# Attention probabilities transposed by DMA instead of by TensorE, in a fused attention and feed-forward layer

### Which function is being tuned?

```python
# x: [8, 2048, 1024] f32; 16 heads of 64; window of 250 positions
xn = layernorm(x)
q, k, v = split(xn @ in_proj_w.T)          # q and k are then rotated (rope)
attn = softmax(where(mask, q @ k.T * 64 ** -0.5, lowest))
s = (attn @ v) @ out_proj_w.T
h = concat([xn, -xn])                      # W: +1 or -1 from booleans
h = 2 * relu(s0 * (h @ W0))                # 2048 -> 4096
h = 2 * relu(s1 * (h @ W1))                # 4096 -> 4096
g = silu(s2 * (h @ W2))                    # 4096 -> 1024
out = x + s * g
```

### What does the change do?

The transposes on TensorE and the copies of ScalarE go. In their place ScalarE, right after it has scaled its half of the probabilities of step p and VectorE's half is done, issues a DMA transpose from the buffer of P to the buffer of PT (two in the steps of the first block that have fewer key tiles). The product with V, and the exponentials that write the same P buffer two steps later, wait for that DMA. PSUM bank 6 is no longer used for this.

```diff
+    s_pt = [sem(f"dma_probT{i}") for i in range(2)]
...
+    def transposed(n):
+
+        count = sum(2 if first_col(m // 32, m % 4) else 1 for m in range(n % 2, n + 1, 2))
+        return s_pt[n % 2], 16 * count
...
-            def prob_transposes(b, p):
-                n = 32 * b + p
-                f = first_col(b, p % 4)
-                e.wait_ge(a_p, n + 1)
-                e.wait_ge(v_p, n + 1)
-                if n:
-                    e.wait_ge(a_pt, n)
-                wait_bank(6)
-                for hh in range(2):
-                    for o in range(f, 384, 128):
-                        ins = e.transpose(ps[6][:].bitcast(F16)[:, hh * 384 + o:hh * 384 + o + 128],
-                                          Pb[n % 2][:, hh * 384 + o:hh * 384 + o + 128], ident[:])
-                ins.then_inc(p_pt, 1)
-
             def attend(b, p):
                 c, i = divmod(p, 4)
                 n = 32 * b + p
                 f = first_col(b, i)
-                e.wait_ge(a_pt, n + 1)
+                e.wait_ge(*transposed(n))
...
-                        if first == 1 and p:
-                            prob_transposes(b, p - 1)
                         if first == 2 and p >= 2:
                             attend(b, p - 2)
...
                 if n >= 2:
-                    e.wait_ge(p_pt, n - 1)
+                    e.wait_ge(*transposed(n - 2))
                 for hh in range(2):
                     e.wait_ge(v_ttr, 2 * n + hh + 1)
...
-            def pt_evict(b, p):
+            def prob_transpose(b, p):
+
                 n = 32 * b + p
                 f = first_col(b, p % 4)
-                e.wait_ge(p_pt, n + 1)
+                e.wait_ge(a_p, n + 1)
+                e.wait_ge(v_p, n + 1)
                 if n >= 2:
                     e.wait_ge(p_av, n - 1)
-                src = ps[6][:].bitcast(F16)[:, 0:768].rearrange("p (h n) -> p h n", h=2)[:, :, f:384]
-                dst = PTb[n % 2][:].rearrange("p (h n) -> p h n", h=2)[:, :, f:384]
-                e.copy(dst, src).then_inc(a_pt, 1)
+                for c0, c1 in ((f, 384), (384 + f, 768)) if f else ((0, 768),):
+                    e.dma_start_transpose(PTb[n % 2][:, c0:c1].rearrange("p (k q) -> p k q", q=128),
+                                          Pb[n % 2][:, c0:c1]).then_inc(s_pt[n % 2], 16)
...
-                    if p:
-                        pt_evict(b, p - 1)
-                        if p >= 5 and p % 4 == 1:
-                            av_evict(b, p // 4 - 1)
+                    if p >= 5 and p % 4 == 1:
+                        av_evict(b, p // 4 - 1)
                     normalise(b, p)
+                    prob_transpose(b, p)
```

More of the change, by code:

```diff
@@ L149, in build_nc @@
     p_sc = sem("pe_scores")
-    p_pt = sem("pe_probT")
     p_av = sem("pe_av")
@@ L156, in build_nc @@
     a_exp = sem("act_exp")
-    a_pt = sem("act_probT")
+    s_pt = [sem(f"dma_probT{i}") for i in range(2)]
     a_av = sem("act_av")
@@ L683, in _ @@
                         if half == 0 and kg == 0:
-                            prob_transposes(b, 31)
                             attend(b, 30)
@@ L689, in _ @@
                                 bank_free[bk] = (v_ttr, 64 * b + 64)
-                            bank_free[6] = (a_pt, 32 * b + 32)
                         if kg == 2:
@@ L843, in _ @@
                 f1_relu(b, NSG - 1, c12, v_c12, 0, 1)
-                pt_evict(b, 31)
                 av_evict(b, 7)
```

### Where does the old version spend its time?

The page is one execution under the profiler, slowest core; times in us unless marked ns, Lnnn a source line. Parts: engine busy times, 40 slices in busy tenths (PEclk is TensorE's granted clock), DMA queues, the critical chain, the costliest instruction groups (busy, mean ns, idle before and its releaser), DMA issues.

```text
span 1638.2 us, 33284 instructions; the slowest of 8 cores (1633.6 to 1638.2 us)
## 1 busy us (share of the span) xinstructions
PE 1599.0 (98%) x12160; PEld 1074.5 (66%) x12160; DVE 703.1 (43%) x1663; ACT 645.5 (39%) x1232; POOL 51.9 (3%) x100
## 2 busy tenths in 40 slices
PE   3999999999999999999999999999999999999998
PEld 1446888884444888887444588888644468888853
DVE  4877666641256333333145533333215543233322
ACT  2226676661122545543122345455202234444421
POOL 0000000000000000000000000000010000000000
PEclk9999999999999999999999999999999999999999
DMA  8874756654654444345655434434565534334452
GB/s 211 192 193 156 251 200 208 219 180 127 156 116 103 148 150 134 125 144 141 154 123 109 129 130 142 142 122 139 128 154 129 116 120 138 123 124 130 124 134 78
DMA packets 68957, 239.36 MB, mean 146 GB/s; under 512 B 8256, under 2 KB 8384, under 8 KB 68800
## 3 DMA queue, kind: packets, MB, share of 16 engines
q1 hardware_dynamic: 57024, 195.29, 36.1%
q0 software_dynamic: 11776, 41.95, 14.1%
HBM read 228.82 MB, written 41.94 MB: 165 GB/s over the span
## 4 chain that ended last, share of the span: by engine, by line
PE 95%; DMA 3%; DVE 1%; issue 1%; SPq 1%; ACT 0%; DVEq 0%; ACTq 0%
PE ps L652 48%; PE ps L676 14%; PE ps L552 13%; PE ps L579 7%; PE ps L529 3%; PE ps L565 3%; PE ps L497 2%; PE ps L512 2%; PE ps L481 2%; DMA k0b<-k0b 2%; DMA ring<-k 1%; PE ps L466 0%; DVE wS L901 0%; SPq L380 0%; DVE wS L915 0%
## 5 line engine op out<-in xcount | busy, mean ns | idle before, releaser
L652 PE MATMUL ps<-h,ring 128*128 128x256 f16 x6400 | 764.2, 273 | 2.5 <-DVE ring L897 2.4
L652 PEld LDWEIGHTS ps<-h,ring 128*128 128x128 fp8e4 x6400 | 616.5, 98 | 99.8 <-issue 21.4
L747 ACT ACTIVATE P<-T,mng 128x384 f16<-128x384 f32 (+2 forms) x256 | 149.9, 586 | 279.1 <-DVE mng L1073 279.1
L1073 DVE CUSTOM_DVE_ANT_0 T<-ps,mask 128x384 f32<-128x384 f32 (+2 forms) x256 | 126.4, 530 | 308.7 <-PE ps L481 308.3
L552 PE MATMUL ps<-xn,ring 128*128 128x512 f16 x1024 | 230.1, 379 | 0.0
L676 PE MATMUL ps<-ring,h 128*128 128x512 fp8e4 x1024 | 224.4, 379 | 0.0
L801 ACT ACTIVATE h<-ps,sg 128x512 f16<-128x512 f32 x128 | 87.9, 687 | 247.2 <-PE ps L552 247.2
L552 PEld LDWEIGHTS ps<-xn,ring 128*128 128x128 fp8e4 x1024 | 100.2, 98 | 120.8
L676 PEld LDWEIGHTS ps<-ring,h 128*128 128x128 f16 x1024 | 99.5, 98 | 118.8
L579 PE MATMUL ps<-xn,ring 128*128 128x512 f16 x512 | 124.0, 389 | 9.4 <-DVE qT L1015 6.6
L780 ACT COPY PT<-ps 128x768 f16<-128x768 f16 (+2 forms) x128 | 94.4, 738 | 22.8 <-PE ps L497 22.8
(11 more groups left out here) (70 smaller groups left out, 1130.2 us busy)
## 6 DMA issues: line engine op xcount, KB each, us to landing
ring<-w1s SPq DMA_DIRECT2D x168, 512.0 KB, 3.7
ring<-wp POOLq DMA_DIRECT2D x64, 512.0 KB, 6.3
ring<-k SPq DMA_DIRECT2D x64, 512.0 KB, 4.2
w1s<-ring SPq DMA_DIRECT2D x32, 512.0 KB, 7.1
w1s<-wS SPq DMA_DIRECT2D x24, 512.0 KB, 6.9
ring<-w0s SPq DMA_DIRECT2D x24, 512.0 KB, 5.1
xb<-x SPq DMA_DIRECT2D x16, 512.0 KB, 5.8
ob<-x POOLq DMA_DIRECT2D x32, 256.0 KB, 4.7
```

What stands on the lines that cost most here:

```text
L652: ins = e.matmul(ps[bk][:, ab * 256:ab * 256 + 256], w[:, (ab * 16 + kc) * 128:(ab * 16 + kc) * 128 + 128], h1[:, form * HF + kc * 256:for ...
L747: e.activation(Pb[n % 2][:, cs], Tb[n % 2][:, cs], AF.Exp, bias=mng[:, col:col + 1], scale=-1.0, accum_out=sums[:, col:col + 1]).then_inc( ...
L1073: e.tensor_tensor_reduce(Tb[n % 2][:, hh * 384 + f:hh * 384 + 384], ps[4 + hh][:, f:384], mask[:, f:384], scale=-0.125, scalar=3.0e38, op0 ...
```

### How long did it take before?

| | |
|---|---|
| time, median of 3 | 1639.32 us |
| profiled execution, its time | 1639.8 us |
| span of its slowest core | 1638.2 us (cores 1633.6 to 1638.2) |
| TensorE busy | 1599.0 us, 98% |
| VectorE busy | 703.1 us, 43% |
| ScalarE busy | 645.5 us, 39% |
| DMA moved | 239.36 MB, mean 146 GB/s |
| chain that ended last | TensorE 95%, DMA 3%, VectorE 1% |

### What was expected?

The prediction took TensorE, busy 98% of the attention stage's span, to bound the kernel: 1639 us less 41 us for the transposes gives 1598, plus 2 us allowed for the first sets makes 1600 us, range 1592 to 1760.

### Did it help?

The kernel now needs 0.87% more time.

| | before | after |
|---|---|---|
| time, median of 6 runs each | 1639.65 us | 1651.03 us (1648.67 to 1665.01) |
| ratio, 95% interval | | 1.0087 (1.005 to 1.0125) |
| core 0 of the profiled execution | 1634.7 us | 1648.6 us |
| granted TensorE clock, mean of core 0 | 0.996 | 0.979 |

The change makes the kernel slower by 0.9%. In some executions of either kernel some of the cores are held at a lower granted clock (in the profiled one cores 2 and 3, at 0.81 from about 50 us on, ahead of the first transpose; in one more of the six runs cores 0 and 1; the other four runs took 1648.7 to 1651.7 us, 0.6 to 0.7% more than before), so the runs that lost most by it are left out of the ratios of the experiments, and what follows is read from other cores, mostly core 0, whose 1648.6 us is that of the typical run.

The account below looks back on a forecast made before the run.

Parts of the forecast that it names:

- Taking 720 transposes off TensorE gives 41 us: Attention stage: 120 sets of six transposes leave TensorE's chain of waits, at 0.34 us a set, 41 us gained.
- The transposes land within 4 to 7 us of their issue: Attention stage: landing estimated from a plain 256 KB DMA's median 4.7 us, said to fit in about 8.4 us of slack.
- The rival that was named: Attention stage: transposes take about 12 us to land, 64 pairs stretch 3.6 us each, about 1830 us; chance of slower 0.38.
- ScalarE has idle time in this stage: Attention stage: the 128 copies ScalarE loses, 94.4 us of busy time, are worth nothing by themselves.
- The slack that had been read: Attention stage: from the probabilities' scaling to the scores two steps later, about 8.4 us for issue and landing.
- I allow 2 us for the first sets, where DMA is busiest: First sets of the attention stage: an allowance of 2 us, taking the forecast from 1598 to 1600 us.

### Why was the prediction wrong?

**Taking 720 transposes off TensorE gives 41 us: right where nothing else changed.** A set of six was forecast at 0.34 us; in blocks 2 to 4 the stage got shorter by 9.9, 10.2 and 10.1 us on one core (96 sets x 0.34 = 33 us forecast, 30.2 measured between the first and the last scores of each block). With DMA transposes in those three blocks alone the kernel took 1609 us, 1.9% less than before.

**The transposes land within 4 to 7 us of their issue, inside the 8.4 us until they are needed: right at the median.** It was 4.9 us on the slowest core, 4.6 in the second block of another, and 5.4 in its first block, with a longest of 10.8. The rival that was named, a landing of 12 us that stretches every pair of steps, did not happen. The Trainium skill, page "Advanced Engine Details and Errata", section "X-Bar Transpose (TRN2)", says that such DMAs are as fast as regular ones; the trace agrees so far that up to 192 KB transposed and 256 KB plain both landed in a median 4.9 us, but not in the time of the DMA engines, of which a transposed byte took 2.4 times as much as a byte of the loads and stores that SyncE issues (figures at the end).

**"ScalarE has idle time in this stage": the step that failed.** The forecast priced the copies that ScalarE loses at nothing for this reason, and the issues that it gains at nothing too: it counted an issue only as a part of the time until the transpose lands, not as work of ScalarE ahead of its other work. An issue of a DMA transpose held ScalarE's queue for 1.2 us at the median, and between its instruction ahead of the issue and the next one ScalarE stood still for 1.5 us at least, and for 2.7 to 4.3 us where two issues follow each other, as against a copy of 0.35 to 0.81 us before. In the first block the copy of the first of the seven products of each group, for which TensorE waits, stands right behind the issue in ScalarE's queue and started only after it. The slack that had been read was that of the third block; in the first, ScalarE was busy for 152.7 of 223.6 us before (111.4 of 224.6 in the second), as it also forms weights there, and in a group that was timed the copy ended 0.7 us before it was needed. TensorE waited 8 times, 22.5 us in all, and ran the 48 matmuls behind each wait in 7.4 to 8.3 us instead of 5.40, 20.5 us more.

**Main cause of the measured outcome:** ScalarE's time for issuing the DMA transposes, ahead of a copy that TensorE waits for, in the first block. On one core that block's stage went from 223.6 to 268.8 us, which took back more than the 30.2 us that the other three had gained. Three measurements show it. With the copy moved ahead of the issue, and the transposes otherwise the same, the wait fell from 22.5 to 0.8 us, the stage to 229.8 us, and the kernel took 1619.8 to 1630.6 us instead of 1651. With the first block's transposes back on TensorE it took 1609. With idle activations of about the issue's net length put there instead, and no DMA, the waits came back (22.9 us), the stage took 260.0 us, and the kernel 1642.5 in its fastest run. Counted with the 8.2 us of transposes that the changed kernel saves in that block, it lost 53.4 us there, and the idle work brings back 36.7. The other 16.7 are left to the waits for landing and to a clock that fell further, which no run told apart.

**"I allow 2 us for the first sets, where DMA is busiest": too little, and the smaller part.** Waits for landing took 8.1 us in the first block. They grow when ScalarE is no longer in the way: with the copy moved ahead they were 16.2 us on the same core, about all that keeps its stage (229.8 us) above the 215 us that it would have without waits (223.6 less 8.2, an estimate). They were longest at the end of the block, where on another core four transposes landed in a median 12.8 us beside seven loads of 512 KB; by which of the engines or queues they were delayed was not tried.

**The range, 1592 to 1760 us, holds the measured 1651 by luck:** it was drawn that wide for a transpose that lands late in every step, and what came was a delay of another kind in one block of four.

### What carries over to other kernels?

Price a DMA as two things: its landing, against the wait that needs it, and its issue, as an instruction in the issuing engine's queue, against whatever stands behind it there. Read the slack in every stage in which the change acts, the busiest one first: three blocks here gained what was forecast, and the one whose rows had not been read decided. And where TensorE is the bottleneck, a short wait can cost more than its length, as the matmuls behind it may run slower: here by 20.5 us behind 22.5 us of waits, with the idle work by 9.6 us behind 22.9.

### What did the runs show of the hardware that was not expected?

- A DMA transpose of up to 128 x 768 f16 from SBUF to SBUF took 1.2 us of the issuing engine's queue at the median (1.1 to 2.8 on core 0). From the end of ScalarE's instruction ahead of it to the start of the next, where that waited for nothing else, 1.5 to 2.2 us passed in the second block and up to 3.2 us in the first. The Trainium skill, page "DMA: Bandwidth & Descriptors", section "Issuing engines are not separate DMA queues", calls the time to initiate a DMA "usually small relative to the DMA itself"; here it was a quarter of the landing (1.2 of 4.9 us), and the measurement decides.
- The granted clock: around the wait at 213.7 to 217.2 us on core 0 it was 0.75 (210 to 220 us), after 1.00, and 0.91 in the ten after that. Behind waits of 1.04 to 3.45 us the eight batches of 48 matmuls took 47% longer (63.7 against 43.2 us), so they ran partly at the lower of the two levels, 1.2 GHz. The Trainium skill, page "TensorE: Matmul & The Clock Gate", section "Why this matters for your kernels", warns of idle gaps between bursts of matmuls for this reason; the trace agrees, with the cost of the clock (20.5 us) nearly that of the waits themselves (22.5 us). With idle work in place of the DMA the waits were up to 2.82 us; six of the eight batches took 6.68 to 7.07 us, and two, behind waits of the same 2.82 us, the full-speed 5.40.
- The 32 transposes of the second block (6.3 MB) went with a rise of the DMA engines' busy share there from 0.43 to 0.66. Over the whole kernel 23.61 MB transposed took 10.4% of the engines' time, where 195.29 MB of loads and stores issued by SyncE took 36.5% and 41.95 MB issued by GpSimd 13.8%: 2.4 and 1.3 times as much per byte.
